# A product of scores split in two, with its operand stacking, its stores, one wait and its last step rearranged

## The chip, the cores and the metric

The program runs on all 8 cores of one Trainium2 chip, one image of the batch on each core, with no traffic between cores. The metric is the device time in microseconds (us) of the slowest core. The engines of a core are called PE (TensorE, matrix products), DVE (VectorE), ACT (ScalarE), POOL (GpSimd) and SP (SyncE, which here only issues DMAs).

## What is computed

```python
def _L1_conv_ref(x, codebook):                 # x: image pixels of 32 channels, codebook: 512 x 32
    xf = x.reshape(b * h * w, d)
    dists = sum(xf ** 2) - 2.0 * xf @ codebook.T + sum(codebook ** 2)
    return codebook[argmin(dists, axis=1)]
...
x = x + _L0_conv_ref(_gn(x), ...)   # Haar bands, three branches of convolutions, attention, inverse Haar
x = x + _L1_conv_ref(_gn(x), L1_conv_codebook)
```

x is 8 x 128 x 128 x 32 in float32. `_gn` subtracts the mean of each channel of the image and divides by its deviation. The first layer is a chain of convolutions; the second finds for each of the 16,384 pixels of an image the nearest of 512 codes and adds it to the pixel.

## The kernel before

Up to about 195 us of the profiled execution a core runs the first layer: convolutions in PE, with weights that DVE splits into a high and a low part. The rest is the second layer, and the change lies there.

**Blocks and tiles.** The 128 columns of the image go in 16 blocks (j = 0 to 15, `JN`) of 8 tiles (k = 0 to 7); a tile is one column, 128 pixels. For a tile PE makes the scores of 128 pixels against 512 codes in one bank (`tile`). DVE takes the maximum (`maximum`), and finds its index in one of two ways: for tiles 6 and 7 directly (`find_direct`), for two groups of three tiles by marks: ACT writes the sign of score minus maximum (`mark_maximum`), PE adds three such maps with weights 1, 2 and 4 (`add_marks`), and DVE looks for the numbers 0 to 6 in the sum (`find_group`, then `first_of_group`). The codes of four columns of a block are fetched by index with indirect DMAs of POOL that add to the output chunk `outc` (`gathers`). The other four go over PE: `spread_indices`, ACT's `spread_copy`, DVE's `one_hot`, PE's `lookup`, ACT's `looked_copy`, and the sum in `image_turn`, one block later; ACT's `image_copy` moves the turned image to `outc`.

**The operand.** Scores are made in float32 quality from rounded parts: image high times code high, image low times code high, image high times code low, and two rows of biases. The three are stacked along the 98 contraction rows (`KST`) of `yst` (image) and `cst` (codes). For each block ACT centres the image and rounds it (`high`: L1052, L1055), POOL makes the low part (`low`, L1570), and SP moves the parts to `yst` with 12 DMAs of 32 KB (`stack`, `stack_part`, L688): 4 of the high part, 4 more of the high part, and 4 of the low part. `yst` has 3 slots. Block 0 is stacked by ACT and DVE copies instead (`stack_high`, `first_stack`). `low_stacked` says which count of `s_yst` stands for a stacked block.

**What sets the order.** Each engine's program is written out by hand, and semaphores tie them. Of DVE's one block: maximum 0, `first_of_group` and, after maximum 5, `one_hot` of the block before, `find_group` 0, maxima 6 and 7, both direct finds, `find_group` 1. The four quarters of the bands that the scores read are finished by DVE (blocks 0 to 7) and POOL (blocks 8 to 15) (`other_quarters`, `s_band`).

**Stores.** An output chunk is two blocks (8 chunks, `outc` holds 2). SP stores a chunk in `store` (L664). ACT waits in `image_copy` of each even block for the store that last read the slot which it is about to write:

```python
                if j < JN:
                    if j % 2 == 0:
                        wait(act, s_store[j // 2 % 2], 16 * (j // 4))
                    columns_out(j, 1).then_inc(s_yev, 1)
```

## Time and profile before

| | |
|---|---|
| median of 3 runs | 392.18 us (389.96 to 393.48) |
| profiled execution, its own time | 390.87 us |
| its span, slowest core (core 4) | 389.0 us |
| spans of the 8 cores | 384.4 to 389.0 us |
| PE, DVE, ACT, POOL busy | 307.7, 269.3, 152.7, 150.6 us |

The span runs from a core's first to its last instruction; 1.87 us of the execution lie outside it. Busy times are sums over the whole span and say little of a single stage. All rows further down are of core 4.

### The profile page before, as it was taken

The page shows a single profiled execution, that of the slowest core. Times are in us where ns is not written, and L with a number is a line of the kernel's source. Part 1 is how long each engine was busy: PE and PEld are TensorE (multiplying, and loading weights), DVE is VectorE, ACT ScalarE, POOL GpSimd, SP SyncE. Part 2 cuts the span into 40 slices and gives each one's busy share as a digit, 9 for nine tenths or more (in the row PEclk, how much of TensorE's full clock was granted, in tenths as well). Part 3 has the DMA queues.
Part 4 walks back from the last instruction along what each step waited for, and adds up shares of the span by engine and source line. Part 5 has one row for each costly group of instructions (what it writes and reads, how often), then busy time and mean ns, then how long its engine had stood idle before and what let it go on. Part 6 is the DMA issues. An engine that isn't in the chain of part 4 may idle for free.

```text
span 389.0 us, 4445 instructions; the slowest of 8 cores (384.4 to 389.0 us)
## 1 busy us (share of the span) xinstructions
PE 307.7 (79%) x1302; PEld 210.3 (54%) x1310; DVE 269.3 (69%) x612; ACT 152.7 (39%) x281; POOL 150.6 (39%) x177
## 2 busy tenths in 40 slices
PE   7999999999999999997910877774978487766840
PEld 4977777777777877785810433332434152334310
DVE  4775316541662877997580999896989889896930
ACT  3750215200320334401350577463656565664520
POOL 1710000000000000177148287767576757675660
PEclk9999999999999999998965689788868976896765
DMA  7416983431021042243001032515142424243211
GB/s 169 137 42 163 241 196 77 95 89 54 15 67 41 24 101 61 62 107 74 2 0 41 21 53 36 89 26 87 33 85 37 75 47 77 47 65 58 32 8 29
DMA packets 32360, 26.84 MB, mean 69 GB/s; under 512 B 17360, under 2 KB 28496, under 8 KB 32336
## 3 DMA queue, kind: packets, MB, share of 16 engines
q1 hardware_dynamic: 22544, 23.94, 24.4%
q0 software_dynamic: 9216, 1.05, 5.8%
q10 hardware_dynamic: 576, 1.57, 1.8%
q8 instruction: 10, 0.16, 0.2%
q14 instruction: 14, 0.11, 0.1%
HBM read 11.02 MB, written 2.10 MB: 34 GB/s over the span
## 4 chain that ended last, share of the span: by engine, by line
PE 46%; DVE 27%; SPq 7%; issue 7%; DMA 4%; POOL 4%; ACT 2%; POOLq 1%; DVEq 0%; ACTq 0%
PE ring L934 32%; DVE top L1411 9%; SPq L688 7%; DMA yst<-yl 3%; PE score L934 3%; DVE landing L1444 3%; DVE found L1416 3%; PE ring L854 2%; PE score L828 2%; DVE landing L1332 2%; DVE direct L1424 2%; PE score L771 2%; PE ring L835 1%; POOL outc L1549 1%; DMA landing<-in_x 1%
## 5 line engine op out<-in xcount | busy, mean ns | idle before, releaser
L1411 DVE MAX8 top<-score 128x8 f32<-128x512 f32 x112 | 72.5, 680 | 24.8 <-PE score L828 21.5
L828 PE MATMUL score<-cst,yst 98*128 98x512 f32 x112 | 58.2, 580 | 34.5 <-DMA yst<-yl 19.4
L934 PE MATMUL ring<-hfp,wring 128*128 128x512 f32 x288 | 70.2, 404 | 0.5 <-ACT hfp L1151 0.5
L934 PEld LDWEIGHTS ring<-hfp,wring 128*128 128x128 f32 x288 | 54.0, 188 | 15.8 <-issue 1.2
L1549 POOL DMA_INDIRECT outc<-in_codebook,direct x32 | 50.1, 1566 | 29.0 <-DVE direct L1424 22.5
L1134 ACT ACTIVATE landing<-score,top 128x512 bf16<-128x512 f32 x80 | 53.7, 698 | 9.2 <-DVE top L1411 7.0
L1549 POOL DMA_INDIRECT outc<-in_codebook,third x32 | 49.7, 1552 | 14.1 <-issue 8.8
L828 PEld LDWEIGHTS score<-cst,yst 98*128 98x128 f32 x112 | 25.3, 240 | 52.7 <-DMA yst<-yl 23.6
L1257 DVE CAST wring<-outc 128x384 fp32r<-128x384 f32 (+2 forms) x40 | 14.2, 356 | 47.0 <-DMA outc<-in_weights 29.6
L1019 ACT ACTIVATE landing<-ring,prm 128x512 f32<-128x512 f32 x18 | 12.3, 688 | 70.5 <-PE ring L934 69.8
L934 PE MATMUL ring<-map,wring 128*128 128x512 f32 x116 | 31.6, 401 | 0.0
L854 PE MATMUL ring<-landing,cparts 128*96 128x512 bf16 x64 | 24.3, 519 | 7.3 <-DVE landing L1444 7.2
L1118 ACT COPY outc<-ring 128x128 f32<-128x128 f32 x32 | 7.1, 269 | 51.6 <-PE ring L804 29.0
L835 PE MATMUL score<-landing,weighted 128*128 128x512 bf16 x47 | 18.1, 508 | 11.2 <-ACT landing L1134 10.3
L1647 POOL MEMSET sidep<- 128x64 f32 x2 | 0.3, 159 | 68.6 <-PE ring L934 68.6
L934 PE MATMUL ring<-sidep,wring 128*128 128x512 f32 (+1 forms) x108 | 26.2, 402 | 0.0
L934 PEld LDWEIGHTS ring<-map,wring 128*128 128x128 f32 x116 | 21.6, 188 | 5.9 <-issue 0.3
L1577 POOL TENSOR_TENSOR hfp<-landing,hfp 128x512 fp32r<-128x512 f32 x6 | 9.3, 1551 | 37.6 <-DVE landing L1332 37.6
L934 PEld LDWEIGHTS ring<-sidep,wring 128*128 128x128 f32 (+1 forms) x108 | 20.3, 188 | 5.6
L1259 DVE TENSOR_TENSOR wring<-outc,wring 128x384 fp32r<-128x384 f32 (+2 forms) x40 | 21.5, 538 | 1.4
L1570 POOL TENSOR_TENSOR yl<-xord,yh 128x256 fp32r<-128x256 f32 x16 | 16.3, 1017 | 15.8 <-ACT yh L1055 15.8
L1424 DVE FIND_INDEX8 direct<-top,score 128x8 uint32<-128x512 f32 x32 | 21.6, 682 | 0.0
(177 smaller groups left out, 492.3 us busy)
## 6 DMA issues: line engine op xcount, KB each, us to landing
outc<-in_weights SPq DMA_DIRECT2D x34, 192.0 KB, 3.0
yst<-yh SPq DMA_DIRECT2D x120, 32.0 KB
hfp<-hfp SPq DMA_DIRECT2D x12, 255.0 KB, 5.9
landing<-in_x SPq DMA_DIRECT2D x8, 256.0 KB, 6.9
out<-outc SPq DMA_DIRECT2D x8, 256.0 KB
yst<-yl SPq DMA_DIRECT2D x60, 32.0 KB
sidep<-hfp SPq DMA_DIRECT2D x12, 127.5 KB, 2.4
sidep<-hfp ACTq DMA_DIRECT2D x12, 127.5 KB, 2.3
```

Of the source, the lines that this page charges most:

```text
L688: sp.dma_start(yst[part * CH:(part + 1) * CH, j % YSLOTS, g].bitcast(F32), src[g * CH:(g + 1) * CH, j % 2].bitcast(F32)).then_inc(s_yst[j ...
L828: nc.tensor.matmul(work[BANK_OF_TILE[k]], yst[0:KST, j % YSLOTS, g, wp], cst[0:KST, :], start=True, stop=True).then_inc(s_tile, 1)
L835: t = nc.tensor.matmul(work[BANK_OF_GROUP[group]], weighted[:, n, :], mark_of(TRIPLE * group + n), start=(n == 0), stop=(n == TRIPLE - 1))
L854: t = nc.tensor.matmul(lookups[0:PARTS * CH, :], cparts[:, b, :], onehot[:, b, :], start=(b == 0), stop=(b == KBLOCKS - 1))
L934: t = nc.tensor.matmul(sums[GBANK[key]][:, 0:width, :], wring[rows, p % NR, PLACE[tap, int(term == WLOW)], :], src[rows], start=(i == firs ...
L1134: nc.scalar.activation(mark_of(k), work[BANK_OF_TILE[k]], ACT.Sign, bias=top8[:, k, 0:1], scale=-1.0).then_inc(s_mark_max, 1)
L1257: nc.vector.tensor_copy(wring[:, p % NR, 0:n, :], stage[p % 2][:, 0:n, :]).then_inc(s_whi, 1)
L1259: nc.vector.tensor_tensor(wring[:, p % NR, n:2 * n, :], stage[p % 2][:, 0:n, :], f32(wring[:, p % NR, 0:n, :]), ALU.subtract).then_inc(s_w ...
L1411: nc.vector.max(top8[:, k, :], work[BANK_OF_TILE[k]]).then_inc(s_top, 1)
L1424: nc.vector.max_index(direct[:, j % IDX_SLOTS, k - 6, :], top8[:, k, :], work[BANK_OF_TILE[k]])\
L1549: nc.gpsimd.indirect_dma_start(outc[:, j // 2 % 2, w * CH:(w + 1) * CH], None, codebook[:, :], bass.IndirectOffsetOnAxis(at, 0), compute_o ...
L1570: nc.gpsimd.tensor_tensor(yl[:, j % 2].rearrange("p w n -> p (w n)"), yc[:, j % 2], f32(yh[:, j % 2].rearrange("p w n -> p (w n)")), ALU.s ...
```

## The change

The score product becomes two: 98 rows as before (of which rows 64 to 95 now are ones against zeros) and, in the same bank, 32 rows of image high against `clow`, code low in a tile of its own. Only two parts are stacked, with 8 DMAs per block in place of 12. PE's wait for both band halves ahead of the first tile goes to `image_turn`, by block. SP no longer stores: ACT issues the stores of chunks 0 to 6 after mark 5 of each odd block from 3 on, and the last chunk is stored in three pieces: its first block by SP, and its second block in two halves of 64 rows by SP and ACT. ACT makes the centred high part of block j + 2 at the head of block j, and mark 0 stands ahead of `image_copy`. In the last block the marks of group 1, `find_group` 1 and `first_of_group` come earlier, and the indirect DMAs of the groups go ahead of the direct ones.

```diff
@@ -59,7 +59,7 @@
 PARTS = 3
-STACKED = 16 * PARTS * BLK
+STACKED = 16 * 2 * BLK
...
@@ -574,6 +577,15 @@
+        OUT_FIRST, OUT_LAST = (slice((XCHUNKS - 1) * CW + h * CW // 2, (XCHUNKS - 1) * CW + (h + 1) * CW // 2)
+                               for h in range(2))
+        def store_last_half(eng, e):
+            eng.wait_ge(s_glast, 16 * BLK)
+            eng.wait_ge(s_pcopy, JN)
+            eng.dma_start(ov[0, e, :, OUT_LAST], outc[e * ROWS:(e + 1) * ROWS, 1, CW // 2:CW]).then_inc(s_slast, 16)
@@ -658,11 +670,11 @@
         def _(sp):
-            def store(c):
-                sp.wait_ge(s_gather[c % 2], gathered(c))
-                sp.wait_ge(s_pcopy, 2 * c + 2)
-                sp.dma_start(ov[0, :, :, c * CW:(c + 1) * CW],
-                             outc[:, c % 2, :]).then_inc(s_store[c % 2], 16)
+            def store_first_half():
+                sp.wait_ge(s_gather[1], gathered(XCHUNKS - 1) - 16 * BLK)
+                sp.wait_ge(s_pcopy, JN - 1)
+                sp.dma_start(ov[0, :, :, OUT_FIRST], outc[:, 1, 0:CW // 2]).then_inc(s_slast, 16)
@@ -678,8 +690,7 @@
                 sp.wait_ge(s_yh, j + 1)
-                for part in (0, 2):
-                    stack_part(j, part, yh)
+                stack_part(j, 0, yh)
@@ -745,11 +756,11 @@
                 stack(j)
-                if j % 2 == 1:
-                    store(j // 2 - 1)
-            store(XCHUNKS - 1)
+            store_first_half()
+            store_last_half(sp, 0)
             for i in range(2):
-                sp.wait_ge(s_store[i], 16 * (XCHUNKS // 2))
+                sp.wait_ge(s_store[i], 16 * (XCHUNKS // 2 - i))
+            sp.wait_ge(s_slast, 16 * 3)
@@ -796,6 +807,7 @@
                 if j < JN:
+                    pe.wait_ge(s_band, half_of(j) + 1)
@@ -809,11 +821,11 @@
                     if j == 0:
-                        pe.wait_ge(s_ysth, 2)
+                        pe.wait_ge(s_ysth, 1)
                         pe.wait_ge(s_parts, 1)
-                        pe.wait_ge(s_high, 2)
+                        pe.wait_ge(s_high, 1)
@@ -826,7 +838,9 @@
                 nc.tensor.matmul(work[BANK_OF_TILE[k]], yst[0:KST, j % YSLOTS, g, wp], cst[0:KST, :],
-                                 start=True, stop=True).then_inc(s_tile, 1)
+                                 start=True, stop=False)
+                nc.tensor.matmul(work[BANK_OF_TILE[k]], yst[0:CH, j % YSLOTS, g, wp], clow[:, :],
+                                 start=False, stop=True).then_inc(s_tile, 1)
@@ -968,7 +982,6 @@
             pe.wait_ge(s_kcode, 2)
-            pe.wait_ge(s_band, 2)
@@ -979,11 +992,14 @@
                 add_marks(j, 0)
+                if j == JN - 1:
+                    add_marks(j, 1)
                     lookup(j - 1)
-                add_marks(j, 1)
+                if j < JN - 1:
+                    add_marks(j, 1)
...
@@ -1055,9 +1071,8 @@
             def code_parts():
-                hh, lo = slice(0, 2 * CH), slice(2 * CH, 3 * CH)
+                hh = slice(0, 2 * CH)
                 act.wait_ge(s_scale2, 1)
-                nc.scalar.activation(chigh[lo, :], cb4[lo, :], ACT.Identity, scale=scale2[lo, :]).then_inc(s_high, 1)
@@ -1126,6 +1141,13 @@
+            def store(c):
+                act.wait_ge(s_gather[c % 2], gathered(c))
+                act.wait_ge(s_pcopy, 2 * c + 2)
+                act.dma_start(ov[0, :, :, c * CW:(c + 1) * CW],
+                              outc[:, c % 2, :]).then_inc(s_store[c % 2], 16)
@@ -1182,21 +1204,25 @@
             for j in range(JN):
+                if j + 2 < JN:
+                    high(j + 2)
+                mark_maximum(j, 0)
                 image_copy(j)
-                for k in range(TRIPLE):
-                    mark_maximum(j, k)
+                mark_maximum(j, 1)
+                mark_maximum(j, 2)
                     mark_maximum(j, k)
-                if j + 2 < JN:
-                    high(j + 2)
+                if j % 2 == 1 and j >= 3:
+                    store(j // 2 - 1)
             image_copy(JN + 1)
+            store_last_half(act, 1)
@@ -1377,15 +1403,13 @@
                 nc.vector.tensor_scalar_add(veps[1][:, :], score[0][:, 1:2], GN_EPS).then_inc(s_veps[1], 1)
-                first_stack(2, yc, s_yc).then_inc(s_ysth, 1)
                 dve.wait_ge(s_scale2, 1)
-                lo = slice(2 * CH, 3 * CH)
                 dve.wait_ge(s_high, 1)
-                nc.vector.scalar_tensor_tensor(out=cst[lo, :], in0=cb4[lo, :], scalar=scale2[lo, :],
-                                               in1=f32(chigh[lo, :]), op0=ALU.mult, op1=ALU.subtract)\
+                nc.vector.scalar_tensor_tensor(out=clow[:, :], in0=cb4[0:CH, :], scalar=scale2[0:CH, :],
+                                               in1=f32(cst[0:CH, :]), op0=ALU.mult, op1=ALU.subtract)\
@@ -1426,7 +1450,7 @@
-                dve.wait_ge(s_find, FINDS * (j + 1))
+                dve.wait_ge(s_find, FINDS * (j + 1) if j < JN - 1 else FINDS * j + 2)
@@ -1452,7 +1476,7 @@
             nc.vector.memset(factors[0:3 * CH, :], 0.0)
-            nc.vector.memset(yst[3 * CH:KST].bitcast(F32).rearrange("p s g w n -> p (s g w n)"), 1.0)
+            nc.vector.memset(yst[2 * CH:KST].bitcast(F32).rearrange("p s g w n -> p (s g w n)"), 1.0)
@@ -1528,11 +1552,15 @@
                 maximum(j, 6)
+                if j == JN - 1:
+                    find_group(j, 1)
                 maximum(j, 7)
+                if j == JN - 1:
+                    first_of_group(j)
                 find_direct(j, 7)
-                find_group(j, 1)
-            first_of_group(JN - 1)
+                if j < JN - 1:
+                    find_group(j, 1)
@@ -1548,17 +1576,24 @@
                     outc[:, j // 2 % 2, w * CH:(w + 1) * CH], None, codebook[:, :],
-                    bass.IndirectOffsetOnAxis(at, 0), compute_op=ALU.add).then_inc(s_gather[j // 2 % 2], 16)
+                    bass.IndirectOffsetOnAxis(at, 0), compute_op=ALU.add)\
+                    .then_inc(s_glast if j == JN - 1 else s_gather[j // 2 % 2], 16)
+                def direct_columns():
+                    for k in (6, 7):
+                        pool.wait_ge(s_find, FINDS * j + k - (3 if j == JN - 1 else 4))
+                        gather(j, *COLUMN[k], direct[:, j % IDX_SLOTS, k - 6, 0:1])
                 pool.wait_ge(s_yev, j + 1)
-                for k in (6, 7):
-                    pool.wait_ge(s_find, FINDS * j + k - 4)
-                    gather(j, *COLUMN[k], direct[:, j % IDX_SLOTS, k - 6, 0:1])
+                if j < JN - 1:
+                    direct_columns()
                     gather(j, *COLUMN[TRIPLE * group + 2], third[:, j % IDX_SLOTS, group:group + 1])
+                if j == JN - 1:
+                    direct_columns()
@@ -1619,6 +1654,7 @@
                     second_half(k)
+            nc.gpsimd.memset(f32(cst[:, :]), 0.0)
             for t in (*lln, *high_maps[0:3]):

```

The order of instructions shows what this makes of a block. On PE, one whole block in the middle of the score stage before, from the tiles that follow the index spread to the next turned image (L828 is a tile, L835 marks, L854 the lookup, L844 the index spread, L790 and L804 the turned image):

```order
221 L828 MATMUL score<-cst,yst 128x512 x2
222 L828 MATMUL ring<-cst,yst 128x512
223 L844 MATMUL ring<-idn,icast 128x128 x4
224 L828 MATMUL score<-cst,yst 128x512
225 L835 MATMUL score<-landing,weighted 128x512 x3
226 L828 MATMUL score<-cst,yst 128x512 x2
227 L854 MATMUL ring<-landing,cparts 96x512 x4
228 L835 MATMUL ring<-landing,weighted 128x512 x3
```

and the same piece now (L840 and L842 are the two products of a tile, L849 marks, L868 the lookup, L858 the index spread):

```order
373 L858 MATMUL ring<-idn,icast 128x128 x4
374 L840 MATMUL score<-cst,yst 128x512
375 L842 MATMUL score<-clow,yst 128x512
376 L849 MATMUL score<-landing,weighted 128x512 x3
377 L840 MATMUL score<-cst,yst 128x512
378 L842 MATMUL score<-clow,yst 128x512
379 L840 MATMUL score<-cst,yst 128x512
380 L842 MATMUL score<-clow,yst 128x512
381 L868 MATMUL ring<-landing,cparts 96x512 x4
382 L849 MATMUL ring<-landing,weighted 128x512 x3
```

Each of the 8 tiles of a block has a second product of 512 columns behind it; the rest stands where it stood. On ACT, an odd and an even block before (L1134 is a mark, L1052 and L1055 the centred high part, L1147 `looked_copy`, L1118 `image_copy`, L1141 `spread_copy`):

```order
158 L1118 COPY outc<-ring 128x4x32 x2
159 L1134 ACTIVATE landing<-score,top 128x512 x3
160 L1141 CAST landing<-ring 128x512
161 L1134 ACTIVATE landing<-score,top 128x512
162 L1134 ACTIVATE landing<-ring,top 128x512
163 L1134 ACTIVATE landing<-score,top 128x512
164 L1052 ACTIVATE xord<-bands,nmean 128x256
165 L1055 CAST yh<-xord 128x256
166 L1147 CAST looked<-ring 96x512
```

and now, from the last marks of an odd block to the middle of the even block behind it (L1156 is a mark, L1149 the store, L1169 `looked_copy`, L1068 and L1071 the centred high part, L1133 `image_copy`, L1163 `spread_copy`):

```order
171 L1156 ACTIVATE landing<-score,top 128x512
172 L1149 DMA out<-outc 2x64x512
173 L1169 CAST looked<-ring 96x512
174 L1068 ACTIVATE xord<-bands,nmean 128x256
175 L1071 CAST yh<-xord 128x256
176 L1156 ACTIVATE landing<-score,top 128x512
177 L1133 COPY outc<-ring 128x4x32 x2
178 L1156 ACTIVATE landing<-score,top 128x512 x2
179 L1163 CAST landing<-ring 128x512
```

The store came into ACT's queue behind mark 5, the high part moved behind `looked_copy` to the head of the next block, and one mark moved ahead of `image_copy`. On SP the stretch between two chunk stores before (L688 is a stacking DMA, L664 the store):

```order
50 L664 DMA out<-outc 2x64x512
51 L688 DMA yst<-yh 32x256 x8
52 L688 DMA yst<-yl 32x256 x4
53 L688 DMA yst<-yh 32x256 x8
54 L688 DMA yst<-yl 32x256 x4
55 L664 DMA out<-outc 2x64x512
```

and now the end of SP's queue (L699 stacking, L677 the first block of the last chunk, L587 half of its second block):

```order
55 L699 DMA yst<-yh 32x256 x4
56 L699 DMA yst<-yl 32x256 x4
57 L699 DMA yst<-yh 32x256 x4
58 L699 DMA yst<-yl 32x256 x4
59 L677 DMA out<-outc 2x64x256
60 L587 DMA out<-outc 64x256
```

Eight stacking DMAs stand where twelve stood, and no store stands between them.

## Rows read from the trace of the kernel before

**Rows 1.** The chain of waits over the whole span, by engine.

```profile
PE 46%; DVE 27%; SPq 7%; issue 7%; DMA 4%; POOL 4%; ACT 2%; POOLq 1%; DVEq 0%; ACTq 0%
```

**Rows 2.** DVE's timeline: maxima opening blocks 0, 1, 3, 4, 15; one_hot (L1444) of block 2.

```profile
213.92 2.49 DVE L1411 MAX8 top<-score 128x8 f32<-128x512 f32 x4 [9.78 <-PE score L828]
...
221.97 0.68 DVE L1411 MAX8 top<-score 128x8 f32<-128x512 f32 x1
...
234.53 1.34 DVE L1444 TENSOR_SCALAR landing<-landing,kown 128x512 bf16<-128x512 f16 x4
...
239.66 0.67 DVE L1411 MAX8 top<-score 128x8 f32<-128x512 f32 x1
...
250.42 0.70 DVE L1411 MAX8 top<-score 128x8 f32<-128x512 f32 x1 [1.54 <-issue]
...
362.81 0.68 DVE L1411 MAX8 top<-score 128x8 f32<-128x512 f32 x1
```

**Rows 3.** Windows: us; busy (instructions) of PE, PEld, DVE, ACT, POOL; clock, DMA share, GB/s.

```profile
230.75:239.66 8.91, 6.39 (x27) 3.14 (x28) 8.91 (x24) 6.00 (x12) 6.96 (x6) 1.00 0.26 41
271.81:280.77 8.96, 8.45 (x36) 4.76 (x35) 8.88 (x23) 6.21 (x14) 4.32 (x4) 0.76 0.21 36
382.00:388.00 6.00, 0.00 (x0) 0.00 (x0) 0.00 (x0) 0.00 (x0) 0.00 (x0) 0.50 0.13 41
```

**Rows 4.** SP's timeline, blocks 3 and 4: start, us of the issues, count.

```profile
238.97 0.66 SPq L664 DMA_DIRECT2D out<-outc  x1
239.73 4.96 SPq L688 DMA_DIRECT2D yst<-yh  x8
244.74 2.49 SPq L688 DMA_DIRECT2D yst<-yl  x4
```

**Rows 5.** PE's timeline: first tiles of blocks 0 and 4.

```profile
213.05 1.19 PE L828 MATMUL score<-cst,yst 98*128 98x512 f32 x2 [12.93 <-POOL bands L646]
...
249.88 0.74 PE L828 MATMUL score<-cst,yst 98*128 98x512 f32 x2 [1.81 <-DMA yst<-yl]
```

**Rows 6.** Timeline of DVE and POOL ahead of block 0.

```profile
200.35 1.62 DVE L1395 CAST yst<-xord 32x256 fp32r<-32x256 f32 x4
200.40 0.66 POOL L1541 TENSOR_TENSOR rstd<-veps,power 128x1 f32<-128x1 f32 x1 [1.91 <-DVE veps L1379]
202.19 1.18 DVE L1395 CAST yst<-yl 32x256 fp32r<-32x256 f32 x4
203.40 0.74 DVE L1387 SCALAR_TENSOR_TENSOR cst<-cb,scale,xt 32x512 fp32r<-32x512 f32 x1
```

**Rows 7.** PE's timeline in block 3, at half clock.

```profile
244.85 1.94 PE L854 MATMUL ring<-landing,cparts 128*96 128x512 bf16 x4
246.58 1.48 PE L835 MATMUL ring<-landing,weighted 128*128 128x512 bf16 x3
```

**Rows 8.** ACT's timeline: mark 5 of block 3, image_copy of block 4.

```profile
243.97 0.71 ACT L1134 ACTIVATE landing<-score,top 128x512 bf16<-128x512 f32 x1
...
250.96 0.43 ACT L1118 COPY outc<-ring 128x128 f32<-128x128 f32 x2 [3.56 <-issue]
```

**Rows 9.** DMA packets by size from 240 to 247 us, then from 247 to 248 us.

```profile
DMA packets 978, 0.61 MB, mean 87 GB/s; under 512 B 555, under 2 KB 850, under 8 KB 978
...
DMA packets 262, 0.09 MB, mean 93 GB/s; under 512 B 189, under 2 KB 262, under 8 KB 262
```

**Rows 10.** SP's two last stores (start of the first, end of the second), its wait behind.

```profile
362.11 19.24 SPq L664 DMA_DIRECT2D out<-outc  x2
...
SPq L752 <- DMA out<-outc: 7.2, 1, 7.2
```

**Rows 11.** DMA issues of the page: KB each, median us to landing.

```profile
sidep<-hfp ACTq DMA_DIRECT2D x12, 127.5 KB, 2.3
```

**Rows 12.** POOL's timeline: first and last indirect DMA of block 15.

```profile
371.94 1.57 POOL L1549 DMA_INDIRECT outc<-in_codebook,direct  x1 [2.50 <-DVE direct L1424]
...
377.68 1.55 POOL L1549 DMA_INDIRECT outc<-in_codebook,third  x1 [0.30 <-issue]
```

More of the change, by code:

```diff
@@ L383, in conv_vq_kernel @@
         cst = sb("cst", [P, CODES], F32R)
+        clow = sb("clow", [CH, CODES], F32R)
         yh = sb("yh", [P, 2, 2, P], F32R)
@@ L528, in conv_vq_kernel @@
         s_gather = [sem(f"s_gather{i}") for i in range(2)]
+        s_glast = sem("s_glast")
         s_store = [sem(f"s_store{i}") for i in range(2)]
         s_yedge = sem("s_yedge")
+        s_slast = sem("s_slast")
         s_codes = sem("s_codes")
@@ L1048, in high @@
                     act.wait_ge(s_yl, 1)
-                    act.wait_ge(s_ysth, 2)
+                    act.wait_ge(s_ysth, 1)
                 elif j > 2:
```

## The prediction, made before the changed kernel ran

> **What bounds the kernel now.** I read the chain of waits first, then the timelines of DVE and PE in the score stage, then those of SP and ACT, and last the DMA packets. In the chain PE has 46% and DVE 27%, and SP's queue and DMA 11% [rows 1]: PE's share is the convolutions, which the change leaves alone, and the rest is the score stage, where the reader is to look at the times at which a block begins. I write S3 for the first maximum of block 3 and so on. In block 2 DVE was busy for the whole 8.91 us at a full clock [rows 3]: that is DVE's floor for a block. But from S3 = 239.66 to S15 = 362.81 us [rows 2] the 12 blocks took 10.26 us each, 20.5 a pair. What ended the waits is in SP's queue: the store of chunk 0 went out at 238.97 (behind ACT's last copy into it), the 12 stacking DMAs of block 4 were issued behind it until 247.23 at 0.62 us each [rows 4], the operand landed 2.65 us later, and PE's tile came at 249.88 [rows 5]; block 4 began at 250.42, with DVE idle ahead of it [rows 2]. Ahead of the stage PE waited 12.93 us in all, to 213.05, for POOL's last band quarter [rows 5]. Behind it, SP's last store ended its issue at 381.35 and SP waited 7.2 us for it [rows 10].
>
> **The start.** The first tile no longer waits for the bands. It needs `cst`, `yst` of block 0 and the low codes. The last of these is L1387, which ended at 204.14. Ahead of it on DVE one stacking step of 1.62 us goes; the scale can follow POOL's rstd, ready at 201.06, instead of waiting until 201.97; then the low stack (1.18) from about 201.9, which POOL's low part sets, and the low codes (0.74): 203.85, and the tile at 204.0 [rows 6]. So 9.05 us of idle PE go. Not all of it is kept. PE is at 1.2 GHz here as it was before, and block 0 now has 16 tile products and 6 mark products. At half clock one product takes 0.43 us: four stand between 244.85 and 246.58 [rows 7]. 22 x 0.43 = 9.5, some 0.4 for the turned image, 0.2 to drain and 0.7 for the last find give S1 = 214.8; DVE alone needs 8.05 from its first maximum, as S1 - S0 was [rows 2], which gives 213.4 at the least. I take 214.6, against 221.97. The stack of block 1 (8 x 0.62 + 2.65 = 7.6 us, begun while block 0 is stacked) is covered by this. POOL's quarters now run beside DVE's block 0; nobody needs them before POOL's low part of block 2, over 5 us ahead of its tile. **Gain at S1: 7.4 us** (6.5 to 8.6).
>
> **Stacking in two parts.** 8 DMAs for 12 and no store in between: SP's queue for a block falls from 7.5 (two blocks and a store: 15.6) to 5.0 us. The wait on the stack at odd-to-even block boundaries goes: high is made at the head of block j for j + 2, low by POOL some 7 us into block j, its 4 issues and landing take 5.2, so the operand is there some 4 us ahead of its tile. What is late next? DVE at 8.91, if nothing else holds. POOL's 4 indirect DMAs and low part have 6.96 busy in a block [rows 3] and stay below.
>
> **The second product on PE.** 8 more products of 512 columns a block: 8 x 0.43 = 3.4 us at 1.2 GHz, half of that at 2.4 GHz. At full clock they lie in PE's waits (6.39 busy of 8.91 with ends that are modelled [rows 3]). At half clock the row from the third mark to the last find, 14 products (3 marks, 4 of tiles 6 and 7, 4 lookups, 3 marks), takes 6.0 us and DVE needs 4.4 to 4.9 for what stands between, so up to 1.3 us of a block come out.
>
> **The store on ACT's queue.** This is the step that I weigh most. The issue itself (0.6 us) lies in ACT's wait for the lookup, behind mark 5. But when it lands matters. Before, the store of chunk 0 went out at 238.97, 0.7 us ahead of S3, and between 240 and 247 us there are 978 - 850 = 128 packets of 2 KB, which is the whole chunk, and none of that size later [rows 9]: it took some 7.5 us to land, like the last one, 0.6 + 7.2 [rows 10]. `image_copy` of block 4 waits for this landing, and did not feel it. Now the store goes out behind mark 5 of block 3, which ended at 244.68 = S3 + 5.0 [rows 8]; it lands at S3 + 5.1 + 7.5 = S3 + 12.6, when block 4 is 3.7 us old, and ACT stands in `image_copy`, ahead of marks 1 to 5 and of `spread_copy`. Behind the landing X come two copies (0.43 [rows 8]), mark 1 and 2 (0.7 and 0.58) and `spread_copy` (0.58): DVE's one_hot can begin at X + 2.3, and from one_hot to the next block are 239.66 - 234.53 = 5.13 us [rows 2]. So the even block ends at X + 7.4, and a pair takes 12.6 + 7.4 = 20.0 us. PE has then been idle for over 3 us. In block 6, behind such an idle time, the clock was 0.76 on the mean, with PE busy 8.45 of 8.96 [rows 3]; so the marks and lookups probably run at half clock, and I add 0.8 of the 1.3 worked out above: **20.8 a pair**, between 20.0 and 21.3, against 20.5. It comes six times, for blocks 4, 6, ... 14. What the stacking gives is taken by this wait. S15 = 214.6 + 18.0 (blocks 1 and 2, 8.91 each and a bit for PE) + 6 x 20.8 = 357.4, against 362.81.
>
> The Trainium skill (DMA: Bandwidth & Descriptors, section "Why a DMA increments its semaphore by 16 and not by 1") says that a DMA from SP or ACT is spread over the largest number of engines up to 16 that divides the slowest dimension on both sides. For this store that is 2, by its shape in the order. The trace agrees: the DMA share behind the last store is 0.13, 2 of 16 [rows 3]. By the same page's section "Issuing engines are not separate DMA queues" another queue does not make it land sooner.
>
> **The last step.** Group 1's marks are made ahead of tiles 6 and 7; they need mark 5 (S15 + 5.0), so tile 6 comes 0.6 to 1.3 later and with it maximum 6; in exchange both direct finds (1.3 us) leave the path to the group indices. At full clock POOL begins at S15 + 8.8, at half clock at S15 + 9.9; before it was 371.94, S15 + 9.1 [rows 12]. I take S15 + 9.3: no gain. Four indirect DMAs take 379.23 - 371.94 = 7.3, landing 1.5 to the store (issued from 380.77). Then the last pieces, 64 KB each on two queues. Bounds: 2.3 us, as 127.5 KB of 32 rows took [rows 11], and 7.2, as the whole chunk [rows 10]. I take 0.6 to issue and 2.4, as their 64 rows are nearest to that row, and 0.5 behind it. End at S15 + 21.5, against 389.0 - 362.8 = 26.2: **gain 4.7 us** (0 to 6). The first block of the chunk goes out some 7 us earlier and is covered. By the engine rule above the halves run on 16 engines, which is the short end.
>
> Other edits cost nothing: POOL's clearing of `cst` lies in its wait for the first statistics, and nothing reads those rows before the score stage, and the ones in 34 rows are one DVE fill ahead of the first input.
>
> **Sum.** 357.4 + 21.5 = 378.9 us of span against 389.0: 10.1 less. The profiled execution's 390.87 becomes 380.8; it stood 1.3 below the median of 392.18, which becomes **382.1 us**.
>
> **Rivals.** (1) *The store does not hold ACT*, because it lands in some 5 us instead of 7.5 (then X lies no more than 1.5 us into the block). For it: half of the old queueing on its two engines goes. Against it: the last store took 7.2 with nothing beside it [rows 10]. A pair is then 2 x 8.91 + 0.4 = 18.2, S15 = 341.8, the end 363.3, the time 366.5. (2) *PE at half clock becomes the bound*, slower than before. A block has 26 products of 512 columns: 11.2 us at 0.43, 12.2 with the small ones. If the clock stayed at 1.2 GHz through blocks 1 to 15, they would take 30 us more than the 140.8 of before and the time would be 410. For it: the clock in block 6; against it: the full clock in block 2 [rows 3], and that a busier PE gets the clock back, as in the middle of block 6. It decides once a pair passes 22.5 us, which is 20.5 plus a sixth of the 12 us won at both ends. (3) *The ends give less*: the halves land like a whole chunk and block 0 is bound by PE, 6 us less: 388.
>
> **Chances.** The forecast 0.60, rival 1 0.20, rival 2 0.08, rival 3 0.12. The forecast's own range is 378 to 386 (pairs of 20.0 to 21.3). To hold 8 in 10 the range takes in rival 1 and most of rival 3: 365 to 388. What a measurement tells from no change is about 1%, 3.9 us: faster 0.84, within 1% 0.08, slower 0.08.
>
> **What would show it.** Step by step in the changed kernel's trace: the first tile near 204 and block 1 near 214.6; no wait of PE's tiles on the stacking DMAs; ACT's `image_copy` of even blocks from 4 on waiting 2 to 3 us for the store, with the odd block's mark 5 some 7.5 us + 0.1 before the release; DVE idle ahead of one_hot in even blocks alone; the last halves landing 2 to 3 us behind their issue. The prediction is wrong if even blocks take 9 us like odd ones, or if DVE waits on PE in most blocks.

## The result, and the profile after

The changed kernel takes **435.06 us** (431.9 to 453.84, 4 runs), the kernel before on the same chip 391.75 (389.96 to 393.48, 4 runs): a ratio of **1.107** with an interval of 1.099 to 1.116. The forecast was 382.1, within 365 to 388. The time is slower where faster was forecast, and 47 us above the end of the range. The profiled execution has a span of 432.2 us on its slowest core, with a mean clock of 0.80 to 0.83 on all eight. In some executions (436.11 and 453.84 us of these four, and all six of the split alone further down) a part of the cores ran longer at a lower clock; the ratios leave such executions out where a kernel has others.

The page of the changed kernel: busy times, the chain by engine, and the three groups that tell the story.

```profile
PE 404.1 (94%) x1438; PEld 241.3 (56%) x1438; DVE 280.3 (65%) x608; ACT 155.3 (36%) x280; POOL 152.7 (35%) x178
...
PE 80%; DVE 11%; issue 2%; DMA 2%; POOL 2%; ACT 1%; POOLq 0%; SPq 0%; ACTq 0%; DVEq 0%
...
L1435 DVE MAX8 top<-score 128x8 f32<-128x512 f32 x112 | 77.2, 695 | 43.6 <-PE score L842 39.5
...
L842 PE MATMUL score<-clow,yst 32*128 32x512 f32 x112 | 71.9, 642 | 0.0
...
L842 PEld LDWEIGHTS score<-clow,yst 32*128 32x128 f32 x112 | 25.8, 230 | 43.2 <-issue 43.2
```

The chain went from 46% PE and 27% DVE [rows 1] to 80% PE. DVE's maxima wait 39.5 us for the second product (L842; L840 is the first). The last line is the one to look at: ahead of the weight loads of the 32-row product the load unit sat idle for 43.2 us with the releaser "issue", which means that the profile shows nothing that it waited for. So I looked for the reason inside PE.

Its windows (us; busy and count of PE, PEld, DVE, ACT, POOL; clock, DMA share, GB/s), for blocks 0, 4 and 6, to be laid beside [rows 3] (the first from just ahead of PE's first tile on):

```profile
202.60:218.12 15.52, 15.46 (x26) 6.08 (x26) 8.28 (x16) 5.46 (x10) 8.95 (x9) 0.50 0.14 41
262.00:275.82 13.82, 13.82 (x37) 5.98 (x36) 9.39 (x23) 6.14 (x12) 6.88 (x5) 0.63 0.15 26
289.69:300.63 10.94, 10.74 (x45) 5.16 (x45) 9.79 (x24) 6.01 (x12) 6.15 (x6) 1.00 0.21 35
```

PE is busy for the whole of the first two, and for 10.74 of 10.94 us of the third. Even at the full clock a block takes 10.94 us, where DVE's floor was 8.91 [rows 3].

PE's timeline shows why. First at a clock of 0.50 (1.2 GHz), then at the full 2.4 GHz: start, duration, instruction.

```profile
204.08 0.80 PE L840 MATMUL score<-cst,yst 98*128 98x512 f32 x1
204.80 0.79 PE L842 MATMUL score<-clow,yst 32*128 32x512 f32 x1
...
263.44 0.50 PE L842 MATMUL score<-clow,yst 32*128 32x512 f32 x1
263.86 0.50 PE L840 MATMUL score<-cst,yst 98*128 98x512 f32 x1
264.29 0.49 PE L842 MATMUL score<-clow,yst 32*128 32x512 f32 x1
```

The starts are 0.72 us apart at half clock and 0.43 at full clock, against the 0.43 at half clock of [rows 7]. And the weight loads at the same two places:

```profile
204.07 0.29 PEld L840 LDWEIGHTS score<-cst,yst 98*128 98x128 f32 x1 [0.44 <-issue]
204.80 0.28 PEld L842 LDWEIGHTS score<-clow,yst 32*128 32x128 f32 x1 [0.44 <-issue]
...
263.86 0.19 PEld L840 LDWEIGHTS score<-cst,yst 98*128 98x128 f32 x1 [0.25 <-issue]
264.29 0.18 PEld L842 LDWEIGHTS score<-clow,yst 32*128 32x128 f32 x1 [0.24 <-issue]
```

Each load starts together with its own product's record, when the product before has had its 0.43 or 0.22 us. A load thus stands in the open ahead of each of them: 0.43 + 0.29 = 0.72 at half clock, and at full clock 0.22 and a load of 0.18 to 0.19, with 0.02 to spare, make the 0.43. By the spacing a load in the open costs 0.29 and 0.21 us.

DVE's timeline, the first maxima of blocks 0, 1, 2, 3, 6 and 15 (to be laid beside [rows 2]):

```profile
204.25 0.70 DVE L1435 MAX8 top<-score 128x8 f32<-128x512 f32 x1 [1.74 <-PE score L842]
...
218.12 0.68 DVE L1435 MAX8 top<-score 128x8 f32<-128x512 f32 x1
...
234.02 0.70 DVE L1435 MAX8 top<-score 128x8 f32<-128x512 f32 x1 [0.38 <-PE score L842]
...
247.97 0.70 DVE L1435 MAX8 top<-score 128x8 f32<-128x512 f32 x1 [0.22 <-PE score L842]
...
289.69 0.68 DVE L1435 MAX8 top<-score 128x8 f32<-128x512 f32 x1
...
409.13 0.68 DVE L1435 MAX8 top<-score 128x8 f32<-128x512 f32 x1
```

The stage starts 9.7 us sooner (204.25 for 213.92), keeps 3.9 us of that at S1 (218.12 for 221.97), and from S1 to S15 a block takes 191.0 / 14 = 13.6 us. The end at 432.2 is S15 + 23.1. So the loss lies in PE's work in a block. Of the 14 blocks two run at the full clock, in 10.94 and 10.97 us; the other twelve have a mean clock of 0.50 to 0.63 and take 12.6 to 15.9 us.

### The profile page after: what moved, and what is told of

Read it like the earlier page. It is cut to its first block, busy times and chain, and to the rows that moved or that the text cites. A ratio compares the mean times of both kernels' runs of the same rounds, so it can differ in the third digit from the quotient of the medians.

```text
span 432.2 us, 4651 instructions; the slowest of 8 cores (421.6 to 432.2 us)
## 1 busy us (share of the span) xinstructions
PE 404.1 (94%) x1438; PEld 241.3 (56%) x1438; DVE 280.3 (65%) x608; ACT 155.3 (36%) x280; POOL 152.7 (35%) x178
## 4 chain that ended last, share of the span: by engine, by line
PE 80%; DVE 11%; issue 2%; DMA 2%; POOL 2%; ACT 1%; POOLq 0%; SPq 0%; ACTq 0%; DVEq 0%
PE ring L948 29%; PE score L842 14%; PE score L840 11%; PE ring L868 6%; PE score L849 4%; PE ring L849 4%; PE score L948 3%; PE ring L842 2%; PE ring L840 2%; DVE landing L1358 2%; PE ring L858 2%; DMA landing<-in_x 2%; PE ring L801 1%; POOL outc L1577 1%; DVE hfp L1358 1%
## 5 line engine op out<-in xcount | busy, mean ns | idle before, releaser
L1435 DVE MAX8 top<-score 128x8 f32<-128x512 f32 x112 | 77.2, 695 | 43.6 <-PE score L842 39.5
L840 PE MATMUL score<-cst,yst 98*128 98x512 f32 x112 | 76.5, 683 | 3.7 <-DVE clow L1411 3.7
L842 PE MATMUL score<-clow,yst 32*128 32x512 f32 x112 | 71.9, 642 | 0.0
L1156 ACT ACTIVATE landing<-score,top 128x512 bf16<-128x512 f32 x80 | 55.1, 693 | 39.8 <-DVE top L1435 35.1
L842 PEld LDWEIGHTS score<-clow,yst 32*128 32x128 f32 x112 | 25.8, 230 | 43.2 <-issue 43.2
L1283 DVE CAST wring<-outc 128x384 fp32r<-128x384 f32 (+2 forms) x40 | 15.3, 382 | 45.7 <-DMA outc<-in_weights 28.5
L840 PEld LDWEIGHTS score<-cst,yst 98*128 98x128 f32 x112 | 28.8, 257 | 27.5 <-issue 21.5
L1169 ACT CAST looked<-ring 96x512 bf16<-96x512 f32 x16 | 9.3, 582 | 63.9 <-PE ring L868 63.9
L868 PE MATMUL ring<-landing,cparts 128*96 128x512 bf16 x64 | 28.4, 594 | 2.4 <-DVE landing L1468 2.4
L948 PEld LDWEIGHTS ring<-map,wring 128*128 128x128 f32 x116 | 21.6, 188 | 6.1 <-issue 0.5
L1285 DVE TENSOR_TENSOR wring<-outc,wring 128x384 fp32r<-128x384 f32 (+2 forms) x40 | 21.5, 538 | 1.4
L1468 DVE TENSOR_SCALAR landing<-landing,kown 128x512 bf16<-128x512 f16 x64 | 22.4, 412 | 0.0
```

Source lines behind the costliest of these rows:

```text
L840: nc.tensor.matmul(work[BANK_OF_TILE[k]], yst[0:KST, j % YSLOTS, g, wp], cst[0:KST, :], start=True, stop=False)
L842: nc.tensor.matmul(work[BANK_OF_TILE[k]], yst[0:CH, j % YSLOTS, g, wp], clow[:, :], start=False, stop=True).then_inc(s_tile, 1)
L868: t = nc.tensor.matmul(lookups[0:PARTS * CH, :], cparts[:, b, :], onehot[:, b, :], start=(b == 0), stop=(b == KBLOCKS - 1))
L948: t = nc.tensor.matmul(sums[GBANK[key]][:, 0:width, :], wring[rows, p % NR, PLACE[tap, int(term == WLOW)], :], src[rows], start=(i == firs ...
L1156: nc.scalar.activation(mark_of(k), work[BANK_OF_TILE[k]], ACT.Sign, bias=top8[:, k, 0:1], scale=-1.0).then_inc(s_mark_max, 1)
L1283: nc.vector.tensor_copy(wring[:, p % NR, 0:n, :], stage[p % 2][:, 0:n, :]).then_inc(s_whi, 1)
```

## Experiments

Theory A, formed from the rows above: the weight load stands in the open whenever the number of rows changes from one product to the next. The rivals were that 8 more products are too many for PE anyway, and that a product of 32 rows is slow in itself. In what follows, "spacing" is the time between the starts of two products that follow each other.

### 98 rows in both products

```diff
-        clow = sb("clow", [CH, CODES], F32R)
+        clow = sb("clow", [P, CODES], F32R)
-                nc.tensor.matmul(work[BANK_OF_TILE[k]], yst[0:CH, j % YSLOTS, g, wp], clow[:, :],
+                nc.tensor.matmul(work[BANK_OF_TILE[k]], yst[0:KST, j % YSLOTS, g, wp], clow[0:KST, :],
```

> The changed kernel with one edit: the second product of a tile also spans 98 rows, with clow in rows 0 to 31 and zeros in rows 32 to 97, so the arithmetic is the same. In the changed kernel each product of a tile stands 0.72 us behind the one ahead of it at half clock and 0.43 at full clock, where the marks stand 0.43 and 0.22 apart. Theory A (a weight load is not overlapped with the product ahead of it when its number of rows changes between 98 or 128 and 32): the spacing falls to 0.43 and 0.22, weight loads no longer wait 0.44 us, a block comes down from some 14 us to 9 to 10.5, and the time to between 370 and 390 us, faster than the kernel before. Theory B (26 products of 512 columns a block bind PE at whatever spacing, with the clock at half): spacing 0.43 at half clock, but a block still takes 12.2 us and the time stays above 405. Theory C (the second product waits because it adds to the bank that the first still writes): spacing and time stay as in the changed kernel, 435.

Measured: **381.78 us** (380.75 to 381.96), ratio 0.979 (0.975 to 0.983). The rows of the low codes from 32 on are zero. The same number of products of the same length, on more rows, and 53.3 us go. PE's timeline, at half clock in block 0 and at full clock in block 2:

```profile
204.28 0.63 PE L842 MATMUL score<-clow,yst 98*128 98x512 f32 x1
204.71 0.63 PE L840 MATMUL score<-cst,yst 98*128 98x512 f32 x1
205.13 0.63 PE L842 MATMUL score<-clow,yst 98*128 98x512 f32 x1
...
230.03 0.40 PE L842 MATMUL score<-clow,yst 98*128 98x512 f32 x1
230.27 0.39 PE L840 MATMUL score<-cst,yst 98*128 98x512 f32 x1
230.50 0.40 PE L842 MATMUL score<-clow,yst 98*128 98x512 f32 x1
```

The spacing is 0.43 at half clock and 0.23 to 0.24 at full clock. The loads lie beside the products before them. The window of block 2 in this kernel, columns as above:

```profile
223.80:232.71 8.91, 7.30 (x36) 4.25 (x36) 8.91 (x25) 5.80 (x13) 6.97 (x6) 1.00 0.26 43
```

PE's busy time is 7.30 us. With 16 changes a block at the 0.21 us that one measured in the changed kernel it is 7.30 + 3.36 = 10.66, and the changed kernel's window from 289.69 has 10.74. DVE fills the block again, and the number of products was not the trouble. Nor was it that the second product adds to the bank that the first still writes: it does so here too.

This kernel is also the one on which the other terms of the prediction can be read, since the term that failed is out of it: see the points below.

### 64, 96 and 65 rows in the second product

```diff
-                nc.tensor.matmul(work[BANK_OF_TILE[k]], yst[0:KST, j % YSLOTS, g, wp], clow[0:KST, :],
+                nc.tensor.matmul(work[BANK_OF_TILE[k]], yst[0:2 * CH, j % YSLOTS, g, wp], clow[0:2 * CH, :],
```

(96 rows: `3 * CH`; 65 rows: `2 * CH + 1`.)

> As the kernel with 98 rows in the second product, but 64 rows: clow in rows 0 to 31, zeros in rows 32 to 63. Theory A in its strict form (any change of the rows in use keeps the load from overlapping): spacing 0.72 and 0.43 us as in the changed kernel and a time of about 435. If only the quarter of the array (32 rows) is special: as with 98 rows.

Measured with 64 rows: **431.95 us** (431.77 to 432.13), ratio 1.107 (1.102 to 1.113). So 32 rows are not special, and I took this for a full confirmation of theory A. It was not: the wording "any change of the number of rows" had only been tried at 64 and 32. The trace of before speaks against it already: there a 98-row product with a 128-row one behind it (34 such pairs with no wait between them) has the next start 0.43 us on at half clock and 0.23 at full. The two runs that follow were made for the same question.

> The second product has 96 rows in place of 32; rows 32 to 95 of the low codes are zero. Rival B (every change of the number of rows from one product to the next exposes the weight load): 96 after 98 is a change like 32 after 98, the starts stand 0.72 and 0.43 us apart and the time is about 432 to 435 us. Rival C (the array is set to a mode of 32, 64 or 128 rows, and only a change of the mode exposes the load): 96 and 98 rows share the mode of 128, the starts stand 0.43 and 0.22 to 0.24 us apart, and the time is that of the kernel with 98 rows in both, 381.8.

> The second product has 65 rows, one more than in the kernel of 64 rows that took 431.95 us; rows 32 to 64 of the low codes are zero. Rival B (any change of the number of rows): about 432. Rival C (modes of 32, 64 and 128 rows): 65 rows no longer fit into 64, so the product shares the mode of the 98 rows and the time falls to 381.8.

Measured: 96 rows **382.02 us** (381.9 to 382.15), ratio 0.979 (0.970 to 0.987); 65 rows **382.99 us** (382.72 to 383.26), ratio 0.981 (0.973 to 0.989). One row more than 64 and 49 us are gone. PE's timeline of the kernel with 64 rows, and below it of the one with 65, both at half clock in block 0:

```profile
206.56 0.79 PE L842 MATMUL score<-clow,yst 64*128 64x512 f32 x1
207.28 0.79 PE L840 MATMUL score<-cst,yst 98*128 98x512 f32 x1
208.00 0.79 PE L842 MATMUL score<-clow,yst 64*128 64x512 f32 x1
```

```profile
204.70 0.63 PE L842 MATMUL score<-clow,yst 65*128 65x512 f32 x1
205.13 0.63 PE L840 MATMUL score<-cst,yst 98*128 98x512 f32 x1
205.56 0.63 PE L842 MATMUL score<-clow,yst 65*128 65x512 f32 x1
```

0.72 with 64 rows, 0.43 with 65. **Theory A falls in its first form and stands in a narrower one**: 65, 96, 98 and 128 rows belong together, 32 and 64 do not belong with them, and only a product of another class than the one before it pays. Whether 32 and 64 are one class or two was not tried. The Trainium skill (TensorEngine Tiling (Array Packing), section "Tiling Modes", "Key Properties") says that changing the tiling mode, and not only the tile, drains the engine; its modes have 32, 64 and 128 rows. The runs agree with this, with the step lying between 64 and 65 rows; what the traces show of it is the load in the open. The Trainium skill's TensorE: Matmul & The Clock Gate, section "The mechanism" of Part 3, says that a weight load overlaps with products in flight "only when row_grp differs" (that is, when it goes to other strips of 32 rows), and a few lines above also lets a load that targets a background buffer run ahead. The first of the two does not hold here, and the measurement decides: the loads of products on the same 98 rows do overlap (spacing 0.43 us at half clock, with a load of 0.33), which is in keeping with the second, and it is the load between 98 and 32 rows that stands in the open.

### Two 32-row products side by side

In tiles 0 and 1 of each block the order is 98, 32, 32, 98 rows:

```diff
-                tile(j, 0)
-                tile(j, 1)
+                tile(j, 0, ((yst[0:KST], cst[0:KST, :]), (yst[0:CH], clow[:, :])))
+                tile(j, 1, ((yst[0:CH], clow[:, :]), (yst[0:KST], cst[0:KST, :])))
```

> The changed kernel with one thing altered: in tiles 0 and 1 of each eight, the order of the four products is 98 rows, 32 rows, 32 rows, 98 rows in place of 98, 32, 98, 32, so two products of 32 rows stand side by side once in eight tiles. Everything computed is the same. Theory A (the weight load stands in the open whenever the number of rows changes from one product to the next, 0.21 us at full clock and 0.29 at half): between the two neighbouring 32-row products the spacing of the starts is about 0.22 us at full clock or 0.43 at half clock, all other spacings stay at 0.43 and 0.72. Two changes of rows in sixteen are gone, so the time falls by about an eighth of the 53 us, 5 to 7 us, to 428 to 430. Rival B (a product of 32 rows is itself slow, its load always in the open): all spacings stay at 0.43 and 0.72 and the time stays at 435.

Measured: **443.34 us** (442.97 to 443.71), ratio 1.136 (1.127 to 1.146), where 428 to 430 was expected. PE's timeline:

```profile
204.16 1.22 PE L841 MATMUL score<-clow,yst 32*128 32x512 f32 x2
205.31 0.80 PE L841 MATMUL score<-cst,yst 98*128 98x512 f32 x1
...
264.86 0.73 PE L841 MATMUL score<-clow,yst 32*128 32x512 f32 x2
265.52 0.50 PE L841 MATMUL score<-cst,yst 98*128 98x512 f32 x1
```

The mechanism shows as theory A has it, read over the two together: they take 1.15 us to the next start at half clock, 0.43 + 0.72, and 0.66 at full clock, about 0.22 + 0.43, so only one load of the two stands in the open, and rival B falls. The start of the second by itself is 0.60 and 0.34 us behind the first, and not the 0.43 and 0.22 that was expected; the first one's record begins with its load, which stands in the open, and the second one's does not. The time went the other way all the same. Two windows, one of the settled blocks of this kernel (block 5), and one of the changed kernel (block 4), both from the reduction that ends a block's finds (L1460) to the next:

```profile
279.73:293.32 13.59, 13.59 (x40) 5.88 (x39) 9.51 (x25) 6.11 (x13) 7.02 (x6) 0.62 0.25 44
```

```profile
262.64:276.55 13.91, 13.91 (x38) 6.04 (x37) 9.48 (x26) 6.14 (x13) 6.79 (x6) 0.63 0.13 22
```

At like clock a block is 0.3 us shorter, where two changes fewer are worth 0.4 to 0.6. But eleven blocks of this kernel, one behind the other from 266.13 on, take 13.54 to 13.61 us at a mean clock of 0.62, and none runs at the full clock, while the changed kernel has among its own two of 10.94 and 10.97 us at 1.00 (and behind each of them one of 12.6 us, at 0.59); the mean clock of the eight cores is 0.76 to 0.78 here and 0.80 to 0.825 there. So the 8 us go with the clock. Why this order of products is granted less was not settled.

### The split alone, and everything but the split

Before, with the split and nothing else; and the changed kernel without the split (three stacked parts, 12 DMAs, one product):

```diff
-                for part in (0, 2):
-                    stack_part(j, part, yh)
+                stack_part(j, 0, yh)
-                                 start=True, stop=True).then_inc(s_tile, 1)
+                                 start=True, stop=False)
+                nc.tensor.matmul(work[BANK_OF_TILE[k]], yst[0:CH, j % YSLOTS, g, wp], clow[:, :],
+                                 start=False, stop=True).then_inc(s_tile, 1)
```

> The kernel before with the split alone: two products of 98 and 32 rows, two stacked parts with 8 DMAs; the band wait, SP's stores, the place of the centred part and the last step as before the change. Theory A and theory B: PE binds the blocks as in the changed kernel, some 14 us each, and without the gains at the start and the end the time is 445 to 455 us. Theory D: clearly under 435, near 392.

> The changed kernel without its split: one product of 98 rows per tile and three stacked parts with 12 DMAs a block, as before the change; the band wait, the stores on ACT's queue, the centred part at the head of a block and the last step as in the changed kernel. Theory A and theory B (the loss is all PE's second product): faster than the kernel before by the gain at both ends. With ACT held in image_copy of even blocks by the store, as the prediction has it (a pair of blocks 20.0 us), the time is 374 to 378; if the store does not hold ACT, 360 to 366. Theory D (the moved stores and the new order cost a good part of the loss): slower than 392.

Measured: the split alone **467.08 us** (461.91 to 474.18), ratio 1.209 (1.199 to 1.220); all but the split **380.56 us** (379.37 to 382.01), ratio 0.976 (0.971 to 0.981). The split alone is 12 us above the upper end of what I expected of it. Block 4 in the profile of the kernel with the split alone:

```profile
272.25:288.73 16.48, 16.48 (x37) 6.94 (x37) 9.61 (x26) 6.11 (x12) 6.45 (x5) 0.50 0.07 4
```

A block that runs wholly at 1.2 GHz takes 16.48 us. The prediction's 12.2 us for 26 products at half clock, plus 16 x 0.29 = 4.6, are 16.8. How many such blocks a kernel has is again set by the clock (its mean was 0.76 to 0.78 on the eight cores); that this makes up the 12 us was not tested.

All but the split is 2.6 us above the upper end of the 374 to 378 expected with ACT held, which had reckoned with pairs of 20.0 us; from block 4 to block 14 they took 20.85 (S4 = 240.29, S14 = 344.55). The kernel without the split stands 1.2 us below the one with two products of 98 rows, within the scatter of both: the split, even rid of the price of the mode, gives nothing here. And of the waits of PE's tiles for the stacking DMAs, six of 19.4 us in all in the kernel before, one of 2.0 us is left with all 12 DMAs a block. So what removed the others lies in the other edits (the store off SP's queue and the high part made earlier, which no run separates), and not in stacking two parts in place of three.

### The band wait alone, and the last step alone

Each is the kernel before with one edit:

```diff
+                    pe.wait_ge(s_band, half_of(j) + 1)
-            pe.wait_ge(s_band, 2)
```

```diff
-            store(XCHUNKS - 1)
+            store_first_half()
+            store_last_half(sp, 0)
```

(and the other half on ACT's queue, with group 1's marks and indices of block 15 ahead of its direct columns, as in the change).

> The kernel before with the band wait alone moved: no wait for the bands ahead of the first tile, but in the turned image by block. The prediction has 9.05 us of idle PE ahead of the first tile; with one product per tile block 0 keeps its 8.05 us, so block 1 begins some 8.5 us earlier and the time is 383 to 385, if the later pairs keep their 20.5 us. Rival: the stack of block 1 (12 DMAs, 7.5 us and 2.65 to land, issued from 204.5) comes at 214.7 and holds block 1, and the time is 385 to 386.

> The kernel before with the last step alone: in block 15 the marks and the find of group 1 earlier, the group's indirect DMAs ahead of the direct ones, and the last chunk stored in three pieces. The prediction has 4.7 us of gain, between 0 and 6, nearly all from the last halves landing in 2 to 3 us instead of 7.2: 386 to 388. Rival (last halves land like a whole chunk): 391.

Measured: the band wait **383.98 us** (383.64 to 384.33), ratio 0.984 (0.981 to 0.988), about 6 to 7 us; the last step **387.75 us** (384.75 to 398.4), ratio 0.992 (0.989 to 0.995), 3 us.

### The store on 16 engines

The prediction said that the store, now on ACT's queue and on 2 DMA engines, lands late and holds ACT in `image_copy`. In the kernel with 98 rows in both products ACT's waits and timeline show it (columns of the first: waited for, us in total, times, longest):

```profile
ACT outc L1133 <- DMA out<-outc: 14.5, 6, 2.5
...
235.95 1.14 ACTq L1149 DMA_DIRECT2D out<-outc  x1
...
244.50 0.43 ACT L1133 COPY outc<-ring 128x128 f32<-128x128 f32 x2 [2.19 <-DMA out<-outc]
```

and behind it, in DVE's timeline, the one_hot that waits for ACT's `spread_copy`:

```profile
246.61 2.39 DVE L1468 TENSOR_SCALAR landing<-landing,kown 128x512 bf16<-128x512 f16 x4 [1.83 <-ACT landing L1163]
```

To test it, each chunk goes out as two DMAs of 64 rows, in the kernel above and in the one without the split:

```diff
-                act.dma_start(ov[0, :, :, c * CW:(c + 1) * CW],
-                              outc[:, c % 2, :]).then_inc(s_store[c % 2], 16)
+                for e in range(2):
+                    act.dma_start(ov[0, e, :, c * CW:(c + 1) * CW],
+                                  outc[e * ROWS:(e + 1) * ROWS, c % 2, :]).then_inc(s_store[c % 2], 16)
```

> The kernel with 98 rows in the second product, and each of the seven chunk stores issued by ACT as two DMAs of 64 rows in place of one DMA whose outermost dimension is 2. In the kernel with 98 rows ACT waited for a store in image_copy 14.5 us in all, 6 times, and pairs of blocks took 20.8 us, 11.9 for the even block and 8.9 for the odd one. Theory A (the store is slow because it runs on 2 of 16 engines, and ACT held by it is what binds): it lands in 3 to 4 us, the wait goes, even blocks take 8.9 to 9.2 us, and the time falls by 16 to 18 us to 363 to 367. Theory B (the write itself takes 7 us whatever its spread): no change, 382. Theory C (the wait goes, but PE, with its 16 tile products, or POOL binds in its place): 368 to 376.

> The kernel with one product per tile and three stacked parts (12 DMAs a block), and the chunk stores issued by ACT as two DMAs of 64 rows. In its form with one DMA ACT waited 15.5 us for stores, 6 times. If the split of the product is worth something beside the rest of the change, this kernel is slower than the one with 98 rows and stores on 16 engines, by waits for the stacking DMAs, 368 or more. If SP's 12 DMAs fit beside the rest once no store stands between them (7.5 us in a block of 8.9), it is the same or 1 us faster: 362 to 366.

Measured: **364.29 us** (363.93 to 375.78), ratio 0.934 (0.929 to 0.938), and without the split **363.35 us** (363.13 to 364.02), ratio 0.931 (0.928 to 0.935). These two beat both kernels; the second is the lowest that was run, though by no more than a microsecond. The window of block 4 with two products of 98 rows, and the chain and the stores of the same run (KB each, median us from issue to landing):

```profile
243.00:251.87 8.87, 7.54 (x38) 4.24 (x39) 8.87 (x24) 5.80 (x13) 7.00 (x6) 1.00 0.23 37
...
DVE 48%; PE 39%; issue 5%; DMA 3%; POOL 2%; ACT 1%; POOLq 1%; SPq 0%; ACTq 0%; DVEq 0%
...
out<-outc ACTq DMA_DIRECT2D x14, 128.0 KB, 2.5
```

A half chunk lands 2.5 us behind its issue, where the whole one held ACT until 244.50, 7.4 us behind the end of its issue (235.95 + 1.14). The wait for the store is gone from ACT's list, even blocks take 8.87 us like odd ones, and DVE is the bound with no idle time in the block. A pair takes 17.7 for 20.8 us, and six pairs give 18.6, against 17.5 measured.

## Why the prediction was wrong

**The step that failed: "8 more products of 512 columns a block: 8 x 0.43 = 3.4 us at 1.2 GHz, half of that at 2.4 GHz. At full clock they lie in PE's waits."** It priced a 32-row product like any product of 512 columns that follows one of its kind. A pair of products takes 2 x 0.72 = 1.44 us at half clock and 2 x 0.43 = 0.86 at full, where a single one took 0.43 and 0.22. The 8 of a block so cost 8.1 and 5.1 us, for the 3.4 and 1.7 of the sum, since with each product comes a change of mode to it and one away from it. They filled PE's waits of 2.5 us and all beyond, and PE became the bound.

**A second step failed with it, the argument against rival 2 that "a busier PE gets the clock back".** A block with the loads in the open takes 10.94 us at the full clock, and 14 of them would be 153 us from S1 to S15. Measured were 191.0, as twelve of the fourteen ran at 0.50 to 0.63. With 98 rows in both products the same stretch is 143.0 us (214.29 to 357.29), with blocks at 0.71 to 1.00. The eight cores of the changed kernel show it as well: from 179.5 to 191.0 us, the shorter the more of their blocks ran at the full clock. So of the 48 us between the two, as an estimate, some 10 are what the loads cost at the full clock, and some 38 come with the lower clock. The lower clock goes with the same edit, 32 rows in place of 98; by what way was not found.

The range had no place for either. The price was taken from [rows 7], products of 128 rows one behind the other, and no upper end was put to it. That is a fault by itself: the value came from the wrong neighbour, and nothing bounded it. The trace of before has no product of 64 rows or fewer; the pairs of unlike rows that it has, 98 and 128, show no price. What it does have is the length of a load, in a row that was not shown ahead of the prediction:

```profile
L828 PEld LDWEIGHTS score<-cst,yst 98*128 98x128 f32 x112 | 25.3, 240 | 52.7 <-DMA yst<-yl 23.6 <-issue 17.5 <-ACT landing L1134 6.1
```

A load of 0.24 us (the mean over both clocks) in the open twice for each of the 8 is 3.8 us a block. With the 1.7 us of the products themselves, and PE's 2.5 us of waits taken off, 3.0 us a block stay, some 48 us over 16 blocks. That would have been an upper end, and a rival with a price. As an estimate it is too high for the full clock, where a block grew from 8.91 to 10.94 us, and says nothing of the clock itself.

**Rival 2** ("PE at half clock becomes the bound", 410 us, 8 in 100) had the direction and the engine: PE is the bound, and a pair of blocks is past 22.5 us from the first. It had part of the mechanism as well: twelve of fourteen blocks ran at 0.50 to 0.63. What it lacked are the loads: PE is the bound at full clock too (10.74 of 10.94 us), and its 12.2 us a block at half clock were 4.6 short of them.

The other steps, read where the failed one is out of the way (98 rows in both products):

- **Start.** S1 predicted at 214.6, measured 214.29; the first tile at 204.0, measured 203.72. Gain of 7.4 predicted; with the band wait alone 6 to 7. That S1 agrees so closely is partly luck: the prediction has all 22 products of block 0 at half clock, but from about 210.0 on the starts of equal products stand 0.23 us apart, at the full clock, and DVE, with no idle time behind 210.5, ends the block. In the changed kernel itself the tile came at 202.66 on its slowest core, and block 0 took back 5.8 of the 9.7 us.
- **Stacking.** No wait of a tile on the stacking DMAs is left among PE's waits, as forecast, and it gave nothing, as forecast: what was late next was the store. That 8 DMAs stand for 12 had little part in it, as the run without the split shows.
- **The store holds ACT.** Six times, 14.5 us in all, up to 2.5 us; predicted 2 to 3 us in six blocks. A pair takes 11.87 + 8.93 = 20.8 us, as forecast. In the changed kernel this wait nearly vanished, for 0.6 us once, because a block took so long that the store had landed. Rival 1 (no hold, 366.5) is wrong for the store as it was; stores of 64 rows, which remove the hold, then reached a time near its own, 364.3.
- **S15** 357.4 predicted, 357.29 measured. **Last step**: the end at S15 + 21.5 predicted, + 21.6 measured; SP waited 1.7 us for the last halves. Alone, on the kernel before, it gave 3 us, for 4.7 predicted (0 to 6).
- **Sum** without the failed term: 382.1 predicted, 381.8 measured.

So one term of the sum was mis-sized, and the edit that takes its price away gives 53 us back, the clock's share in them included.

The Trainium skill (DMA: Bandwidth & Descriptors, section "Why a DMA increments its semaphore by 16 and not by 1") gave the reason for 2 engines in the prediction; by the same rule two DMAs of 64 rows spread over 16. The run of 364.29 us agrees by its times (2.5 us to landing for 7.4); a count of the engines is not in the views shown.

## What to carry to other kernels

Before a product is split, look at the rows that it and its neighbours contract over: here a product of 32 or 64 rows among ones of 98 and 128 pays a whole weight load on the way in and on the way out, 0.21 us each at 2.4 GHz and 0.29 at 1.2, and padding it with zero rows to 65, 96 or 98 took that away (382.99, 382.02 and 381.78 us). Price an operation that the trace lacks by what changes at its borders and not by its own length alone, and let the upper end include its set-up in the open. Where a DMA's landing holds an engine, count the DMA engines it uses before moving its issue to another queue: here that was worth 17.5 us, more than the band wait and the last step together.

## What the runs showed of the hardware that I had not expected

- Products of 65, 96 and 98 rows stand among those of 98 and 128 at no price on TensorE (spacing 0.43 and 0.22 to 0.24 us), 32 and 64 do not (0.72 and 0.43); the step lies between 64 rows (431.95 us) and 65 (382.99).
- Of two 32-row products side by side only one has its load in the open: they take 1.15 us to the next product at half clock and 0.66 at full, where two such loads would make it 1.44 and 0.86.
- An engine that is busy without a break did not get the full clock for it. In the changed kernel PE is 94% busy, and its clock in the score stage was 0.50 in block 0, 0.63 in block 4 and 1.00 in block 6 (from 202.66 to 234.02 its records leave no idle time at all, and the clock was 0.50); with two products of 98 rows, where PE is busy for 7.30 of 8.91 us, it was 1.00 in block 2, and 0.91 to 0.94 over the run. The prediction's argument that "a busier PE gets the clock back" is therefore not borne out. What in the mix of products sets the grant was not found.
